# First batch: converting the value and output weights one projection slot sooner

### What does this kernel compute?

```python
# 16 heads of 32; seq1 = x, seq2 = f
q = (seq2 + b_self) @ Wq + bq
k = concat([seq1 + b_prev, seq2 + b_self]) @ Wk + bk
v = concat([seq1, seq2]) @ Wv + bv
score_prev = q . k[:, :, :l1] * SCALE        # 512 x 512 per head, masked by length
score_self = (q * k[:, :, l1:]).sum(-1) * SCALE
weights = softmax(concat([score_prev, score_self], -1))
x = x + ((weights[..., :-1] @ v1 + weights[..., -1:] * v2) @ Wo + bo)
x = x + attention(x + embed[stage], f, f)    # one head of 512
x = x + layernorm(x + adapter(x)) * gamma + beta
x = x + lora(x) + lang_embed
```

### What was edited?

ScalarE converts the high half of source 2 (value weights) behind Q 0 instead of Q 1, and that of source 3 (output weights) behind K 1 instead of K 2. VectorE gets a table of its own: the low half of source 2 behind K 1 instead of Q 1, that of source 3 behind Q 1 instead of K 2. The order of conversions, their counts on the semaphores and their instructions stay.

```diff
-WEIGHTS_AT = {("IN", 5): (1, 0), ("IN", 7): (0, 1), ("K", 0): (1, 1), ("Q", 1): (2, 1), ("K", 2): (3, 1)}
+WEIGHTS_AT = {("IN", 5): (1, 0), ("IN", 7): (0, 1), ("K", 0): (1, 1), ("Q", 0): (2, 1), ("K", 1): (3, 1)}
+
+LOW_AT = {**WEIGHTS_AT, ("Q", 0): None, ("K", 1): (2, 1), ("Q", 1): (3, 1)}
...
                     if kind == "IN":
                         take_low(step, b, fT, step[1] + 1)
-                    if not tail and step in WEIGHTS_AT:
+                    if not tail and LOW_AT.get(step):
                         if step == ("K", 0):
                             biases_k(0)
-                        weight_low(*WEIGHTS_AT[step])
+                        weight_low(*LOW_AT[step])
```

### Where does the old version spend its time?

One profiled execution on the slowest core, in us unless ns is written; L12 is line 12 of the kernel. 1 busy time (PEld: TensorE's weight loads), 2 busy tenths in 40 slices (PEclk: granted clock), 3 DMA queues, 4 the chain that ended last, 5 costly groups with the idle time before them and its releaser, 6 DMA issues.

```text
span 1298.2 us, 19231 instructions
## 1 busy us (share of the span) xinstructions
PE 1258.6 (97%) x6697; PEld 523.2 (40%) x6697; DVE 860.6 (66%) x1561; ACT 848.3 (65%) x1795; POOL 489.5 (38%) x428
## 2 busy tenths in 40 slices
PE   7899999999999999999999999999999999999996
PEld 4332454325543344433544245442454324543243
DVE  5976449764697547974389743886449855597544
ACT  4898349873598636985379753888439873598631
POOL 6414344143632246321553416514244143532024
PEclk9999999999999999999999999999999999999996
DMA  6303532135223152242521334213442136222020
GB/s 216 72 16 108 108 69 70 56 91 109 50 65 106 53 98 63 52 125 47 97 62 50 116 74 82 55 53 108 93 77 62 43 98 127 52 66 89 5 33 33
DMA packets 156142, 98.85 MB, mean 76 GB/s; under 512 B 107338, under 2 KB 130182, under 8 KB 156046
## 3 DMA queue, kind: packets, MB, share of 16 engines
q1 hardware_dynamic: 155984, 97.61, 31.1%
q10 hardware_dynamic: 62, 0.01, 0.0%
HBM read 40.81 MB, written 8.40 MB: 38 GB/s over the span
## 4 chain that ended last, share of the span: by engine, by line
PE 70%; DVE 14%; ACT 13%; issue 2%; POOL 1%; ACTq 0%; POOLq 0%; DVEq 0%
PE bank L476 24%; PE banks L476 13%; PE banks L1441 8%; PE bank L1457 8%; DVE nmx L1093 7%; ACT banks L814 6%; PE banks L1376 4%; ACT big L865 4%; PE bank L1278 3%; PE bank L1404 2%; PE bank L1409 2%; PE bank L1431 2%; PE bank L1467 1%; DVE y L1051 1%; ACT bank L894 1%
## 5 line engine op out<-in xcount | busy, mean ns | idle before, releaser
L814 ACT ACTIVATE banks<-banks,nmx 128x512 f32<-128x512 f32 x512 | 341.7, 685 | 41.6 <-DVE nmx L1093 39.4
L1093 DVE TENSOR_REDUCE nmx<-banks 128x1 f32<-128x512 f32 x512 | 328.8, 686 | 16.9 <-PE banks L1376 16.0
L865 ACT ACTIVATE big<-banks 128x1024 f32<-128x1024 f32 x256 | 248.0, 1021 | 54.4 <-PE banks L1441 53.4
L476 PE MATMUL bank<-fT,w_hi 128*128 128x512 f16 x768 | 255.7, 379 | 0.7 <-DVE fT L1007 0.6
L1376 PE MATMUL banks<-KQ 97*128 97x512 f16 x512 | 195.8, 382 | 11.0 <-ACT banks L814 10.8
L1441 PE MATMUL banks<-KQ 98*128 98x512 f16 x512 | 143.5, 383 | 3.6 <-ACT big L865 0.2
L476 PE MATMUL bank<-fT,w_lo 128*128 128x512 f16 x384 | 145.4, 379 | 0.0
L511 POOL TENSOR_TENSOR half<-qk,ones 128x512 f16<-128x512 f32 x64 | 66.7, 1042 | 206.4 <-ACT qk L796 197.9
L511 POOL TENSOR_TENSOR split<-tiles_in,ones 128x512 f16<-128x512 f32 x56 | 60.4, 1079 | 222.3 <-DMA xT<-split 206.2
L1457 PE MATMUL bank<-big,V 128*32 128x512 f32 x1024 | 136.4, 605 | 0.0
L586 POOL TENSOR_TENSOR x<-x,bo_rows 128x512 f32<-128x512 f32 x32 | 40.1, 1286 | 208.1 <-DMA x<-in_x_dram 208.1
(11 more groups left out here) (154 smaller groups left out, 1821.4 us busy)
## 6 DMA issues: line engine op xcount, KB each, us to landing
KQ<-half SPq DMA_DIRECT2D x384, 64.0 KB, 2.0
tiles_in<-in_x_dram SPq DMA_DIRECT2D x32, 256.0 KB, 7.7
x<-in_x_dram SPq DMA_DIRECT2D x8, 1024.0 KB, 5.9
out_dram<-x SPq DMA_DIRECT2D x32, 256.0 KB, 2.0
tiles_in<-in_fside_BxSxS_dram SPq DMA_DIRECT2D x28, 256.0 KB, 3.7
w<-in_L_cond_W_dram SPq DMA_DIRECT2D x16, 256.0 KB, 4.7
b2r<-in_L_cond_b_dram SPq DMA_DIRECT2D x8, 256.0 KB, 4.6
gr<-in_L_cond_gamma_dram SPq DMA_DIRECT2D x8, 256.0 KB, 5.5
```

The costliest lines, as they stand in the source:

```text
L476: mm = eng.matmul(out_ap, pairs[n][0], pairs[n][1], start=(first and n == 0), stop=(last and n == len(pairs) - 1))
L814: eng.activation(bank(step, i)[:, v, :], bank(step, i)[:, v, :], ACT.Exp, bias=nmx[:, t, h:h + 1], accum_out=esum[:, t, h:h + 1]).then_inc ...
L865: eng.activation(big[:, n % 2, 2 * u:2 * u + 2, :], bank(step)[:, :, :], ACT.Exp).then_inc(read(step), 1)
L1093: eng.tensor_reduce(nmx[:, t, h:h + 1], bank(step, i)[:, v, :], AX_X, ALU.max, negate=True).then_inc(max_done, 1)
```

### What were the times without the change?

| quantity | value |
|---|---|
| median of 3 runs | 1299.4 us |
| profiled execution | 1299.96 us |
| its span | 1298.2 us |
| TensorE matmul busy | 1258.6 us (97%) |
| VectorE busy | 860.6 us (66%) |
| ScalarE busy | 848.3 us (65%) |
| GpSimd busy | 489.5 us (38%) |
| chain that ended last | PE 70%, DVE 14%, ACT 13%, issue 2%, POOL 1% |

### What was expected?

The prediction took the first batch's score stream to be bound by ScalarE, not TensorE. A first exponential 3.5 us sooner, less 0.5 us taken back, gave 3.0 us (0.23%): 1296.4 us, range 1294.0 to 1299.4.

### Did it help?

New time over old: 0.9979, so close to no change.

| quantity | before | after |
|---|---|---|
| median | 1299.22 us (22 runs) | 1296.30 us (22 runs) |
| range of the runs | 1297.53 to 1302.82 | 1294.51 to 1302.98 |
| ratio after / before | | 0.9979, 95% interval 0.997 to 0.9987 |
| span of the profiled execution | 1298.2 us | 1294.0 us |
| TensorE idle in front of scores (L1376, now L1378) | 11.0 us | 8.1 us |

The kernel is 2.9 us faster, 0.2%, and the interval (1.7 to 3.9 us) keeps clear of no change.

The account below looks back on a forecast made before the run.

Parts of the forecast that it names:

- The stream of scores is bound by ScalarE, so its start sets its end: First batch's score stream: ScalarE busy 35.00 of 35 us between 43 and 78 us; its start sets when everything later starts.
- The first exponential comes 3.5 us sooner: Start of the first batch's score stream: first exponential at about 38.2 us instead of 41.70, both low halves done by about 34.
- 0.5 us are given back because ScalarE starves early in the stream: Early score stream: TensorE's rate is close to ScalarE's, so ScalarE now and then starves; 0.5 us taken off the gain.
- Nothing behind it waits, so the gain reaches the end whole: After the first batch's score stream: nothing waits for a fixed time, so the 3.0 us gain reaches the end whole, once.
- The route to a slower kernel: Ahead of the first score: conversions lengthen GpSimd's splits, stacking transfers slip by more than 3.5 us; time about 1301 us.

### Why was the prediction right, and where its terms were off?

The forecast was 1296.4 us, 0.23% faster; measured were 1296.3 and a ratio of 0.9979 (0.997 to 0.9987). The mechanism held. That the number came within 0.1 us is partly luck: errors of both signs cancel in it, and the interval is 2.2 us wide.

**The main cause.** In the kernel before, VectorE wrote the low half of the output weights for 3.3 us, up to 41.0 us, while the first score had been there since 37.4. It could not do so earlier because ScalarE made the high half behind the eviction of the third K at 36.1; until 37.75 VectorE waited for it (and was not yet writing when the score was issued at 37.03, as the prediction has it). ScalarE and VectorE in the kernel before:

```profile
36.08 0.69 ACT L796 ACTIVATE qk<-bank,bias_k 128x512 f32<-128x512 f32 x1 [3.05 <-PE bank L476]
36.67 1.99 ACT L758 ACTIVATE w_hi<-V 128x1024 f16<-128x1024 f32 x2
...
37.75 3.32 DVE L962 SCALAR_TENSOR_TENSOR w_lo<-V,w_hi 128x1024 f16<-128x1024 f32 x2 [1.65 <-ACT w_hi L758]
```

The change lets both halves be made in idle time, both low halves are done at 33.4, and the first exponential comes at 37.6 instead of 41.7. Leaving that low half out of the kernel before, with ScalarE's conversion in its old place, gave 1297.1 us instead of 1299.4; writing it twice more in front of the first maximum of the changed kernel cost 4.6 us (1300.9), as much as the first exponential moved.

**The stream of scores is bound by ScalarE, so its start sets its end: right.** In the kernel before ScalarE was busy 35 of 35 us in the middle of it. From the first exponential to the transpose of all maxima it is 46.92 us before and 47.18 after.

**The first exponential comes 3.5 us sooner: slightly undersized.** It came 4.11 us sooner in the profiled executions, of which 0.29 us was a difference at the start; 3.82 are the change's. The missing 0.3 is a wait that the sum had not counted: the value weights' low half delayed the second self-key product to 35.36, and its bank held TensorE in front of the third Q, whose first matmul followed the last by 0.50 us instead of the usual 0.22. Now that product starts at 33.35, and the first score comes at 36.45.

**0.5 us are given back because ScalarE starves early in the stream: there, but oversized.** ScalarE waits 0.20 us for a maximum at 45.16, and the stream became 0.26 us longer (47.18 - 46.92), so 3.56 us had been won at the transpose.

**Nothing behind it waits, so the gain reaches the end whole: not so in the profiled pair, and open beyond it.** The interval from there to the second batch's transpose grew from 154.36 to 155.00 us. In the changed kernel's profiled execution VectorE's four copies of the small adapter matrix took 4.65 us instead of 2.30, beside GpSimd's additions to x, and TensorE waited twice, 0.43 us in all, for what VectorE did next; the other 0.2 us were not traced. The other traces go the same way: where the copies took 2.3 to 2.8 us this interval is 154.3 us, where they took 4.1 to 4.7 us it is 154.8 to 155.7. The fast kind was seen in the kernel before, in that kernel with the output weights' low half left out, and in the changed kernel with that low half back in its old place on VectorE. So the slow kind does not follow from the change alone, and the kernel before has it in its second batch (4.63 us). Whether the change makes it more frequent in the first, and what makes the copies slow in one execution and not in another, is open. With these terms the sum is 3.82 - 0.26 - 0.64 = 2.92 us, against 3.5 - 0.5 = 3.0 in the forecast; the last of them comes from single executions, and the medians, known to about 1 us, can neither confirm nor exclude it.

**What moving the value weights adds is not settled by the times.** Moved alone they win nothing that shows (1299.4 us). With the output weights moved alone, behind them at the old place, the product of the second self-key waits for both low halves and TensorE waits 2.39 us for it; the time was 1298.7 us, ratio 0.999 (0.9975 to 1.0006). How much of the gain that leaves is not settled by this interval.

**The route to a slower kernel: its mechanism was there, its price was not.** The forecast feared that the conversions beside GpSimd's splits would make the stacks late by more than 3.5 us. The splits did lengthen. In the changed kernel's profile three of the second group's four took 1.92 to 2.02 us, where in the kernel before only the last did. The first score came without such a wait at 36.45 us, but closely: the stack follows the end of GpSimd's last split of the first group by 9.30 us, and that ended at 27.07.

Three executions, in which the projections ran 1 to 2 us earlier than in the kernel before, show the feared wait. They are those with the value weights moved alone, with the output weights' low half back in its old place, and with that low half left out. In them the first group's last split stood beside the value weights' low half and took 2.09 us instead of 1.16 (GpSimd, then VectorE, with the value weights moved alone):

```profile
25.79 2.09 POOL L515 TENSOR_TENSOR half<-qk,half 128x512 f16<-128x512 f32 x1
...
25.64 3.31 DVE L964 SCALAR_TENSOR_TENSOR w_lo<-x,w_hi 128x1024 f16<-128x1024 f32 x2
```

With the output weights moved alone, in an execution just as early, that split had no conversion beside it and took 1.15 us. In each of those three the first score waited for its stack by 1.5 to 1.8 us and came 9.30 us after that split had ended (27.88 to 37.19, 27.73 to 37.03, 27.34 to 36.64). So in an execution of this form the collision delays the first score by about 0.9 us; this is an estimate from 2.09 - 1.16, and what it costs at the end was not measured. The feared 3.5 us are not reached: the score still came between 36.6 and 37.2 us, at most 0.2 us after the 37.03 of the kernel before. Leaving the output weights' low half out of the changed kernel won nothing (1296.7 us), so the collision of that half costs nothing that can be measured here; what the value weights' collision costs in the median is open.

### What carries over to other kernels?

A preparation that several engines share (here high half, then low half) is as late as its first link: look for what releases the late one, not only for where it stands. With the high half early, the low half could stay in its old place in the program and the kernel still took 1296.3 us.

When work moves into idle time ahead of a stream that one engine bounds, the gain is how much sooner that engine starts. Then look at what the start waits for next. Here the output weights' low half could go altogether without a gain (1296.7 us): in the changed kernel's profile the first score stands right behind the projections in front of it, and the stack of K and Q by DMA is ready only about 0.1 us sooner (27.07 + 9.30 = 36.37 against 36.45, an estimate with the 9.30 us of the three other executions); in three other executions that stack was the limit.

### What did the runs show of the hardware?

The low conversion of 128x1024 elements takes 1.21 us where no GpSimd instruction was under way when it started, and 2.06 to 2.17 us where GpSimd's tensor-tensor instructions run back to back beside it; those in turn grow from 1.04 to 2.02 us. In the changed kernel the value weights' two instructions took 1.21 each and the output weights' 2.06 and 2.17. The Trainium skill, page "SBUF — State Buffer", section "Who interferes with whom", says that a VectorE instruction with two SBUF inputs contends with a GpSimd instruction that reads SBUF, that the shared ports are an exclusive lock, and that issue order decides who blocks. The traces agree: both are slow in turns, by 0.8 to 1.0 us, about the length of one of the other's. VectorE's second instruction started at 28.1, ahead of GpSimd's at 28.33, and kept its 1.21 us, while GpSimd's took 1.92.

The changed kernel, GpSimd's timeline (the K and Q halves of the second group):

```profile
28.33 1.92 POOL L513 TENSOR_TENSOR half<-qk,ones 128x512 f16<-128x512 f32 x1 [1.27 <-ACT qk L798]
30.33 2.02 POOL L515 TENSOR_TENSOR half<-qk,half 128x512 f16<-128x512 f32 x1
32.31 2.02 POOL L513 TENSOR_TENSOR half<-qk,ones 128x512 f16<-128x512 f32 x1
34.40 1.15 POOL L515 TENSOR_TENSOR half<-qk,half 128x512 f16<-128x512 f32 x1
```

The third of these ends at 34.33, 0.9 us after VectorE's last low instruction, and the fourth, with VectorE idle, is back at 1.15 us.

The start of the program comes in two forms: in four of the eight profiled executions the second K is evicted between 25.8 and 26.7 us, in the other four between 27.5 and 28.1. In three of the four early ones the first score then waits 1.5 to 1.8 us for its stack, and comes no sooner than in the late ones. What decides the form was not tried.
